# An attention and sign-weight block in groups of 512 tokens, with x and the weights laid out by the host

## The edit

The program is written anew with groups of 512 tokens (four tiles), so q and k matmuls are 512 columns wide; those of group 1 run in two halves of 256 between the stages of group 0. The host hands over x a second time transposed (`xt`), the weights in the order of the tiles, and the sign weight transposed. The softmax works on the two diagonal 64x64 blocks alone, and subtracts the maximum; there are no mask matmuls. The v bias is added when the attention product leaves PSUM, and the output bias is added to x by GpSimd. The first norm's scale is not applied: the second sum is taken of the centred tile, and its effect on the epsilon is carried into the second variance. The PSUM ring is one of four banks, with two score tiles of two banks each.

```diff
-GTOK = 256
-NG = S // GTOK
+NG = 4
+GT = 512
+RING = 4
...
+            def project_qk(c, g):
...
+                for m in range(8):
+                    if g == 0:
+                        pe.wait_ge(s_w[m], 16)
+                    b = bank((c, g, m))
+                    for k in range(NK):
+                        mm = pe.matmul(
+                            b[:, :], w[:, m * 1024 + k * 128: m * 1024 + (k + 1) * 128],
+                            xT[:, (g % 2) * 4096 + k * GT: (g % 2) * 4096 + (k + 1) * GT],
+                            start=(k == 0), stop=(k == NK - 1))
+                    mm.then_inc(s_fill, 1)
...
+            project_qk("q", 0)
+            project_qk("k", 0)
+            pe.wait_ge(s_act, EMPTIED[("k", 0, 7)])
+            scores(0)
+            pe.wait_ge(s_x[2], 16)
+            project_half("qh", 0)
+            scores(1)
+            project_half("kh", 0)
+            scores(2)
+            for i in range(4):
+                pe.wait_ge(s_wv[i], 16)
+            project_v(0)
+            project_v(1)
+            scores(3)
+            project_v(2)
+            project_v(3)
+            pe.wait_ge(s_x[3], 16)
+            project_half("qh", 1)
+            attend(0)
+            project_half("kh", 1)
+            attend(1)
...
+            project_o(0)
+            attend(2)
+            project_o(1)
+            attend(3)
+            project_o(2)
+            project_o(3)
+            pe.wait_ge(s_sign, 4)
+            for g in range(1, NG):
+                n = 4 * g
+                if g > 1:
+                    pe.wait_ge(s_x[2 + g], 16)
+                    project_qk("q", g)
+                    project_qk("k", g)
...
+                scores(n)
+                feed_forward(n - 4)
+                feed_forward(n - 3)
+                scores(n + 1)
+                feed_forward(n - 2)
+                feed_forward(n - 1)
+                scores(n + 2)
+                project_v(n)
+                project_v(n + 1)
+                scores(n + 3)
+                project_v(n + 2)
+                attend(n)
+                project_v(n + 3)
+                attend(n + 1)
+                project_o(n)
+                attend(n + 2)
+                project_o(n + 1)
+                attend(n + 3)
+                project_o(n + 2)
+                project_o(n + 3)
+            for n in range(12, 16):
+                feed_forward(n)
...
+            center(0)
+            sign(0)
+            sq1(0)
+            center(1)
+            sign(1)
+            sq1(1)
+            center(2)
+            sign(2)
+            center(3)
+            sign(3)
...
+            def subtract_max(n):
...
+                for b in range(2):
+                    r = slice(64 * b, 64 * b + 64)
+                    last = dve.tensor_reduce(m[r, :], sc[r, :, 64 * b:64 * b + 64], axis=AX.X, op=ALU.max)
+                step(last)
+                for b in range(2):
+                    r = slice(64 * b, 64 * b + 64)
+                    last = dve.tensor_tensor(
+                        ee[r, :, :], sc[r, :, 64 * b:64 * b + 64],
+                        bass.AP(mx, 64 * b * NT * H + n * H, [[NT * H, 64], [1, H], [0, 64]]), ALU.subtract)
...
+            def second_sum(n):
+
+                dve.wait_ge(s_rb, n + 1)
+                dve.wait_ge(s_sq1, n + 1)
+                add_to_residual("f", n, zsum, nm2, s_nm2)
...
+            for m in range(8):
+                load_columns(wq, wq_h, s_wq, m)
+            gp.memset(p[:, :], 0.0).then_inc(s_zero, 1)
+            for m in range(8):
+                load_columns(wk, wk_h, s_wk, m)
+            load_half(0, s_x[2])
+            load_rows(wv, wv_h, s_wv)
+            load_half(1, s_x[3])
+            load_rows(wo, wo_h, s_wo)
+            gp.dma_start(bo[:, :], bass.AP(bo_h.tensor, 0, [[0, 128], [1, D]])).then_inc(s_bo, 16)
+            for n in range(XS):
+                load_residual(n)
+            load_rows(ws, wf_h, s_wf)
```

More of the change, by code:

```diff
@@ L15, with fill_order @@
 D = 1024
-NCH = 8
+NK = 8
 H = 8
-GTOK = 256
-NG = S // GTOK
+NG = 4
+GT = 512
+NT = 16
 SCALE = float(D // H) ** -0.5
 EPS = 1e-5
[L24 to L31, removed]
+RING = 4
+XS = 6
+def fill_order():
+    out = [("q", 0, m) for m in range(8)] + [("k", 0, m) for m in range(8)]
+    out += [("qh", 0, j) for j in range(4)] + [("kh", 0, j) for j in range(4)]
+    out += [("v", t, hf) for t in range(4) for hf in range(2)]
+    out += [("qh", 1, j) for j in range(4)]
+    out += [("a", 0, hf) for hf in range(2)]
+    out += [("kh", 1, j) for j in range(4)]
+    out += [("a", 1, hf) for hf in range(2)]
+    out += [(c, t, hf) for c, t in (("o", 0), ("a", 2), ("o", 1), ("a", 3), ("o", 2), ("o", 3)) for hf in range(2)]
+    for g in range(1, NG):
+        n = 4 * g
+        if g > 1:
+            out += [("q", g, m) for m in range(8)] + [("k", g, m) for m in range(8)]
+        out += [("f", t, hf) for t in range(n - 4, n) for hf in range(2)]
+        out += [(c, n + t, hf) for c, t in (
+            ("v", 0), ("v", 1), ("v", 2), ("a", 0), ("v", 3), ("a", 1), ("o", 0), ("a", 2),
+            ("o", 1), ("a", 3), ("o", 2), ("o", 3)) for hf in range(2)]
+    out += [("f", t, hf) for t in range(12, 16) for hf in range(2)]
+    return out
+FILLS = fill_order()
+NUM = {key: n for n, key in enumerate(FILLS)}
+BY_ACT = ("q", "k", "qh", "kh", "v")
+EMPTIED = {}
+for _n, _key in enumerate(FILLS):
+    EMPTIED[_key] = sum((k[0] in BY_ACT) == (_key[0] in BY_ACT) for k in FILLS[:_n + 1])
 def build_program():
@@ L83, in build_program @@
[L83 to L105, removed]
@@ new lines, in build_program @@
+        e = sb("e", [128, 2 * 512], F32)
+        p = sb("p", [128, 2 * 1024], BF16)
+        pT = sb("pT", [128, 4 * 1024], BF16)
+        ao = sb("ao", [128, 2 * 1024], BF16)
+        xr = sb("xr", [128, XS * D], F32)
+        rb = sb("rb", [128, 2 * D], BF16)
+        rT = sb("rT", [128, 4 * D], BF16)
+        bo = sb("bo_sb", [128, D], F32)
+        junk = sb("junk", [128, D], BF16)
+        bias = sb("bias", [128, 24], F32)
+        mx = sb("mx", [128, NT * H], F32)
+        den = sb("den", [128, NT * H], F32)
@@ new lines, in build_program @@
+        rden = sb("rden", [128, NT * H], F32)
+        rsum = sb("rsum", [128, 2 * NT], F32)
+        zsum = sb("zsum", [128, 2 * NT], F32)
+        nm1 = sb("nm1", [128, NT], F32)
+        ss1 = sb("ss1", [128, NT], F32)
+        eps1 = sb("eps1", [128, NT], F32)
+        nm2 = sb("nm2", [128, NT], F32)
+        ss2 = sb("ss2", [128, NT], F32)
+        var2 = sb("var2", [128, NT], F32)
+        lnv = sb("lnv", [128, NT], F32)
+        rstd = sb("rstd", [128, NT], F32)
+        pb = [ps(f"pb{i}", [128, 512]) for i in range(RING)]
@@ L111, in build_program @@
+        psc = [ps(f"psc{i}", [128, 1024]) for i in range(2)]
+        s_fill = sem("s_fill")
         s_scores = sem("s_scores")
-        s_free0 = sem("s_free0")
-        s_ao = sem("s_ao")
+        s_act = sem("s_act")
         s_exp = sem("s_exp")
-        s_sign = sem("s_sign")
[L117 to L128, removed]
-        s_dve = sem("s_dve")
[L131 to L135, removed]
@@ new lines, in build_program @@
+        s_rb = sem("s_rb")
+        s_sq1 = sem("s_sq1")
+        s_sq2 = sem("s_sq2")
+        s_lnv = sem("s_lnv")
+        s_rstd = sem("s_rstd")
+        s_sign = sem("s_sign")
+        s_dve = sem("s_dve")
+        s_diff = sem("s_diff")
+        s_p = sem("s_p")
+        s_nm1 = sem("s_nm1")
+        s_nm2 = sem("s_nm2")
+        s_var2 = sem("s_var2")
+        s_out = sem("s_out")
+        s_step = sem("s_step")
+        s_zero = sem("s_zero")
+        s_xb = sem("s_xb")
+        s_x = [sem(f"s_x{i}") for i in range(6)]
@@ new lines, in build_program @@
+        s_wq = [sem(f"s_wq{i}") for i in range(8)]
+        s_wk = [sem(f"s_wk{i}") for i in range(8)]
+        s_wv = [sem(f"s_wv{i}") for i in range(4)]
+        s_wo = [sem(f"s_wo{i}") for i in range(4)]
+        s_wf = [sem(f"s_wf{i}") for i in range(4)]
+        s_bias = sem("s_bias")
+        s_bo = sem("s_bo")
+        s_xr = [sem(f"s_xr{i}") for i in range(XS)]
+        s_pT = [sem(f"s_pT{i}") for i in range(4)]
+        s_rT = [sem(f"s_rT{i}") for i in range(4)]
+        s_y = [sem(f"s_y{i}") for i in range(XS)]
@@ L240, in bias_row @@
                 for hf in range(2):
-                    bank = bank1()
-                    for kk in range(NCH):
+                    b = bank(("o", n, hf))
+                    for k in range(NK):
                         mm = pe.matmul(
-                            bank[0:1, 0:512], bvc[:, kk:kk + 1],
-                            wo[:, kk * D + hf * 512: kk * D + (hf + 1) * 512],
-                            start=(kk == 0), stop=(kk == NCH - 1))
-                    mm.then_inc(s_fill1, 1)
@@ L281, in ffn @@
-            def ffn(g, s):
-                pe.wait_ge(s_lfm[s], 16 * (g + 1))
-                if g == 0 and s == 0:
-                    for oc in range(NCH):
```

(204 more changed lines are left out.)

817 lines of the change are left out of this document (254 added, 563 removed).

## The program it belongs to

```python
def attn(src, Wq, bq, Wk, bk, Wv, bv, Wo, bo):      # HEAD = 8, BLOCK = 64, dk = 128
    q = (src @ Wq + bq).reshape(B, nb, 64, 8, 128)   # k and v alike
    scores = einsum('bnqhd,bnkhd->bhnqk', q, k) * 128 ** -0.5   # within a block of 64 tokens
    probs = softmax(scores, axis=-1)
    out = einsum('bhnqk,bnkhd->bnqhd', probs, v).reshape(B, S, 1024)
    return out @ Wo + bo

x = L0_attn_src                                      # (8, 2048, 1024) float32
x = layernorm(x + attn(x, ...))                      # no scale or shift, eps = 1e-5
x = layernorm(x + einsum('bsi,oi->bso', x, sign(weight)))
```

## Where the time went without the edit

| | before |
|---|---|
| median of 3 runs | 452.8 us (448.58 to 453.3) |
| time of the profiled execution | 455.81 us |
| its span, slowest core | 453.5 us (cores 444.1 to 453.5) |
| TensorE matmuls busy | 339.4 us, 75% |
| VectorE / ScalarE busy | 169.7 us, 37% / 137.7 us, 30% |
| chain that ended last | TensorE 60%, DMA 24% |
| TensorE waiting for x transposed | 52.0 us, longest 42.9 us |

### Its profile

How to read it: one execution, slowest core, us unless ns; L and a number is a source line. 1 busy time by engine, 2 the same in 40 slices (tenths; PEclk the granted TensorE clock), 3 DMA queues, 4 the chain that set the end, 5 groups by cost and what they waited for, 6 DMA issues and landing times.

```text
span 453.5 us, 6109 instructions; the slowest of 8 cores (444.1 to 453.5 us)
## 1 busy us (share of the span) xinstructions
PE 339.4 (75%) x2104; PEld 198.8 (44%) x2128; DVE 169.7 (37%) x400; ACT 137.7 (30%) x269; POOL 27.4 (6%) x44
## 2 busy tenths in 40 slices
PE   0002938947619999989999999999999999996340
PEld 0001823416503458447744854584476448442110
DVE  5000004140102662564274436616542843464332
ACT  0000512512800417232532535162335317241100
POOL 2001002100000010010001000100100000000000
PEclk9999985987867999999999999999999999998675
DMA  6999979991290465249226645751582341123002
GB/s 89 169 174 170 206 120 138 140 243 38 46 185 0 94 134 145 24 71 225 56 45 144 142 43 95 142 137 24 115 189 46 65 122 31 25 40 116 14 10 93
DMA packets 71167, 46.55 MB, mean 103 GB/s; under 512 B 59847, under 2 KB 59873, under 8 KB 71138
## 3 DMA queue, kind: packets, MB, share of 16 engines
q0 software_dynamic: 11952, 31.47, 33.8%
q1 hardware_dynamic: 59186, 14.70, 19.6%
HBM read 37.77 MB, written 8.39 MB: 102 GB/s over the span
## 4 chain that ended last, share of the span: by engine, by line
PE 60%; DMA 24%; issue 4%; ACT 3%; SPq 3%; DVE 3%; POOL 1%; DVEq 0%; ACTq 0%; POOLq 0%
PE pb L193 21%; PE pb L289 14%; PE pb L272 11%; PE pb L229 9%; DMA wk_sb<-wk 7%; DMA wo_sb<-wo 6%; DMA sws_sb<-wf 3%; DMA x_fm<-x_bf 2%; SPq L665 2%; PE psc L216 2%; PE pb L277 2%; DMA x_bf<-x 2%; PE psc L211 2%; DMA ln1fm<-ln1bf 1%; DVE sqs L489 1%
## 5 line engine op out<-in xcount | busy, mean ns | idle before, releaser
L193 PE MATMUL pb<-x_fm,wq_sb 128*128 128x256 bf16 x512 | 60.7, 282 | 52.0 <-DMA x_fm<-x_bf 52.0
L289 PE MATMUL pb<-swt_sb,ln1fm 128*128 128x512 bf16 x248 | 63.0, 412 | 24.6 <-DMA ln1fm<-ln1bf 13.3
L193 PEld LDWEIGHTS pb<-x_fm,wq_sb 128*128 128x128 bf16 x512 | 51.2, 101 | 61.0 <-issue 53.6
L272 PE MATMUL pb<-wo_sb,ao_sb 128*128 128x512 bf16 x248 | 60.1, 380 | 2.2 <-ACT ao_sb L372 1.5
L193 PE MATMUL pb<-x_fm,wk_sb 128*128 128x256 bf16 x512 | 58.7, 276 | 3.6 <-ACT k_fm L334 3.6
L229 PE MATMUL pb<-wv_sb,x_fm 128*128 128x512 bf16 x248 | 57.2, 390 | 1.4 <-issue 1.4
L334 ACT ACTIVATE q_fm<-pb,bcol 128x256 bf16<-128x256 f32 x64 | 26.7, 470 | 93.8 <-PE pb L193 93.8
L193 PEld LDWEIGHTS pb<-x_fm,wk_sb 128*128 128x128 bf16 x512 | 50.3, 99 | 10.6 <-issue 3.9
L289 PEld LDWEIGHTS pb<-swt_sb,ln1fm 128*128 128x128 bf16 x256 | 25.9, 104 | 58.1 <-issue 35.5
L482 DVE SCALAR_TENSOR_TENSOR r<-pb,ln 128x512 f32<-128x512 f32 x32 | 21.5, 689 | 77.4 <-PE pb L289 77.4
L450 DVE TENSOR_REDUCE ssum<-probsn 128x8 f32<-128x1024 bf16 x16 | 19.5, 1220 | 76.8 <-ACT probsn L360 76.8
(11 more groups left out here) (54 smaller groups left out, 195.5 us busy)
## 6 DMA issues: line engine op xcount, KB each, us to landing
x_tm<-x POOLq DMA_DIRECT2D x8, 1024.0 KB, 7.6
y<-outb POOLq DMA_DIRECT2D x7, 1024.0 KB, 6.4
x_bf<-x POOLq DMA_DIRECT2D x8, 512.0 KB, 9.1
wq_sb<-wq POOLq DMA_DIRECT2D x1, 2048.0 KB, 20.6
wk_sb<-wk POOLq DMA_DIRECT2D x1, 2048.0 KB, 33.9
wv_sb<-wv POOLq DMA_DIRECT2D x1, 2048.0 KB, 26.8
wo_sb<-wo POOLq DMA_DIRECT2D x1, 2048.0 KB, 27.2
sws_sb<-wf POOLq DMA_DIRECT2D x8, 256.0 KB, 5.9
```

Source lines behind the costliest of these rows:

```text
L193: mm = pe.matmul(bank[:, (m % 2) * GTOK:(m % 2 + 1) * GTOK], wt[:, kk * D + m * 128: kk * D + (m + 1) * 128], x_fm[:, slot * 2048 + kk * G ...
L272: pe.matmul(bank[:, 0:512], ao[:, s * 1024 + kk * 128: s * 1024 + (kk + 1) * 128], wo[:, kk * D + hf * 512: kk * D + (hf + 1) * 512], star ...
L289: mm = pe.matmul(bank[:, 0:512], ln1fm[:, kk * GTOK + s * 128: kk * GTOK + (s + 1) * 128], swt[:, kk * D + hf * 512: kk * D + (hf + 1) * 512],
```

## Forecast, written ahead of the run

Loading was taken to bound the kernel until operands arrive, then TensorE. The terms 13 + 13 + 303 (four groups) + 5 (sign-weight stall) + 9 (tail) gave 343 us; the forecast was 342 us, 80% range 325 to 362 us.

## On the chip

The kernel now needs 10.0% less time.

| | before | after |
|---|---|---|
| median | 452.53 us (448.58 to 453.3) | 407.11 us (404.89 to 412.91) |
| ratio, with 95% interval | | 0.8996 (0.891 to 0.9081) |
| profiled execution, its span | 455.81 us, 453.5 us | 405.53 us, 404.0 us |
| TensorE matmuls busy | 339.4 us, 75% | 310.2 us, 77% |
| VectorE busy | 169.7 us, 37% | 179.6 us, 44% |

The kernel became faster by 10%, 45 us. The forecast was 342 us, range 325 to 362; the time lies outside it. Medians of the later runs were taken beside other runs of the kernel before (455.15 and 457.74 us), so kernels of different calls are compared by their ratios. The medians count every run; the ratios leave out slow ones, like the 412.91 us here, in which four cores had a granted clock of 0.86 to 0.91.

The account below looks back on a forecast made before the run.

Parts of the forecast that it names:

- 3.2 us per 256 tokens: Steady stretch: removing the mask and bias-row matmuls, all TensorE time on the path, shortens a 256-token period by 3.2 us.
- 75.7 us for 512 tokens: Steady stretch: a group of 512 tokens takes 75.7 us, bounded by TensorE; four groups make 303 us.
- short stalls on the ring of four banks and on VectorE: Group 1: these stalls were taken to be roughly offset by faster x and weight loads, so no time was added.
- end at 102 us: Front: group 1's q and k, v and the output projection fill TensorE to about 102 us.
- the first q and k: Front: the first group's q and k, 28 us of TensorE work, end near 41 us.
- 5 us stall for the sign weight: After the front: the sign weight arrives near 100 us, its last sign waits for the fourth centred tile; about 5 us.
- idle over that work: Front: 13 us of TensorE idle beyond the 28 us of first q and k work, which end near 41 us.
- 9 of tail: End of the kernel: the tail, no longer ending in two serial transposes per tile, takes an estimated 9 us.
- The rival: Softmax chain, about 8 us a tile, exposed behind in-order queues for all 16 tiles: 471 us; slower given 0.02.

## Looking back

### Why the prediction was right in direction and wrong in size

**The main cause of the gain.** Two parts of the change are enough for all of it: the host hands over x and the sign weight transposed, and the mask and output-bias matmuls are gone. The kernel before with the host's layout alone (and its mask rows loaded earlier, a wait of 7.9 us before) took 429.1 us (ratio 0.941). With those matmuls left out besides, and so without the mask and the output bias in the result, it took 406.3 us (0.891); the whole change took 407.1 us (0.900), and the intervals of the two ratios overlap. What the rest of the new program wins at the front it loses again in the steady stretch. From the profiled spans, split at token 1024, the middle, where group 2 of the new kernel begins:

| | to token 1024 | from there to the end |
|---|---|---|
| before | 249.0 us | 204.5 us |
| before, with host layout | 223.7 | 205.1 |
| and mask and bias matmuls left out | 212.8 | 191.6 |
| after | 197.8 | 206.2 |

The new program is 15.0 us better than the third line up to token 1024 and 14.6 us worse after it. Of the 15.0 us, 9.0 are its first matmul: it starts at 14.8 us instead of 23.8, with wq loaded in eight pieces instead of one; the rest was not separated.

**Right: what a matmul left out is worth.** The prediction gave 3.2 us per 256 tokens for the mask and bias-row matmuls, all of it on the path. Left out of the old structure they took the period from 41.1 to 37.7 us, 3.5 us. Its 75.7 us for 512 tokens is what the old structure then took, 75.3 us.

**Wrong: the new program was given the old program's pace.** The prediction let TensorE bound the new program as it had bound the old one: it multiplied that 75.7 us by four groups, with "short stalls on the ring of four banks and on VectorE" set off against faster loads. The matmuls of a group of 512 tokens did take 75.8 us, in part by luck, since 2 us of that are a lower clock behind the stalls; but the period was 88.6 us, 12.8 of it without a matmul, in each of groups 2 and 3. Between a group's scores and its attention product, from 226.6 to 269.0 us, VectorE works 36.5 of 42.4 us, in order, while TensorE has 30.9 us of work and then waits for VectorE to empty banks.

```profile
226.60:269.00 42.40, 30.86 (x169) 14.93 (x172) 36.45 (x66) 12.85 (x28) 13.80 (x12) 0.98 0.40 118
```

Each diagonal-block operation of the new softmax covers 64 partitions and 512 columns in 0.69 us, and there are six of them besides one sum per tile, where the old softmax did one sum and one product of 1.22 us each on 1,024 columns: about 5 us a tile instead of 2.6. The two operations of the old softmax, in the kernel before:

```profile
L450 DVE TENSOR_REDUCE ssum<-probsn 128x8 f32<-128x1024 bf16 x16 | 19.5, 1220 | 76.8 <-ACT probsn L360 76.8
...
L455 DVE SCALAR_TENSOR_TENSOR probsn<-probsn,rden 128x1024 bf16<-128x1024 bf16 x16 | 19.6, 1225 | 1.9 <-DVE rden L453 0.3
```

The output bias, which the change moved to GpSimd, adds to the same stretch: VectorE instructions that run beside GpSimd's addition are held up, in group 2 by 2.0, 2.2 and 1.2 us, which is 5.3 of the 36.5 us. No run took the addition away. With groups of four tiles the softmax and the second norm of the group before fall in one half of the period, while VectorE is idle in the q and k projections of the same group (no instruction from 200 to 220 us). With the maximum left out the period was 83.5 us; with one eviction (VectorE taking an attention product out of its PSUM banks) moved ahead of the last tile's maximum instead it was 85.5; with the maximum left out and that eviction moved ahead of the last tile's normalisation, and holds in the load queue besides (told below), 78.1 us; the holds alone left it at 88.6. So both the amount of VectorE's work and its place in the queue count: the two together cut TensorE's idle time from 12.8 to 4.4 us, and about 2 us more came from the clock, which no longer fell. Whether more than four banks, or smaller groups in the new program, would do the same was not tried.

**Wrong: the front was summed by bytes and by TensorE's work.** The prediction let group 0's output projection end at 102 us; it ended at 135.8. The transposes of the probabilities, 3.1 us each when the load queue is quiet, took 20.0 to 41.1 us beside loads that, but for group 2's x, had all been issued in the first 26 us; and the next stages waited for them. With the output weight held back until the first two transposes had landed, and the residual tiles and the sign weight until the other two had, they took 3.1 to 15.0 us and the projection ended at 112.3 us, 23.5 us earlier; the 10 us still missing to 102 were not traced, but for the 3 us by which the first q and k ended late (44.1 us instead of 41). But the holds also put back 12.4 us as a longer wait for the sign weight, so that only 10.7 us were left at token 1024, and the kernel took 395.9 us (ratio 0.868). How much of that wait is the sign weight's own bytes, and how much the centred tile's transpose beside loads (12.6 us on its chain), was not separated. The forecast of a 5 us stall for the sign weight came out, 4.6 us, by luck: TensorE got to that wait 34 us later than forecast.

**Wrong: 13 us counted twice.** The idle time before the first matmul, 13 us, stood in the sum a second time as "idle over that work". The prediction's own stages end at 330 us, not 343. This slip hid part of the error: by its stages token 1024 should have begun at 155 us (102 + 5 + 48) and began at 197.8; the two periods were 26 us longer than forecast, and the last products and the tail took 28.8 us instead of 23 (14 of matmuls, 9 of tail). That is 43 + 26 + 6 = 75 us, about 404.0 - 330. Of the 43 us, 33.8 had arisen by the end of group 0's output projection, and 9.8 came behind the wait for the sign weight, in the half of group 1 that has the stalls on VectorE.

**The rival named the place, with too high a price.** It had the softmax chain exposed at 8 us for each of 16 tiles, which would have made the kernel slower, 471 us. TensorE's idle time was 12.8 us a group, so at most 3.2 us a tile were exposed, behind the in-order queues as that sentence said. It deserved a term in the sum, not a sentence beside it.

### What to carry to other kernels

Price a stretch by every engine that works in it, not by the busiest over the whole span: VectorE was at 44% of the span and yet set the pace of the half-group in which its softmax fell, where it worked 36.5 of 42.4 us. When a group is made larger, ask which engine's work is then bunched behind one point of the order. And put no bulk loads in flight beside a small transfer that the chain needs: hold them back, and look at where the held bytes are then awaited. (More buffers ahead of the transfer might do as well; no run tried it.)

### What the runs showed of the hardware

A transpose by DMA beside queued loads took 26.7 us to land, against a median of 3.1 us for the same size. The next three, each issued while an earlier one was still on its way, took 38.2, 41.1 and 20.0 us; in all, the four took 70 us, from 52.1 to 122.4 us. The first did not wait for all earlier loads to drain, since it landed at 78.7 us, while pieces of the sign weight, issued by 25.3 us, landed after 100 us. The Trainium skill, "DMA: Bandwidth & Descriptors", section "Queues, rings and completion order", says that each DMA engine takes turns between the queues that have work, a packet at a time. The trace agrees in kind: the transpose advances beside the loads, and slowly; how long a turn lasts no run here shows.

Half the partitions cost the same time: 0.69 us for 64 partitions by 512 columns on VectorE, the 0.69 us of its 128-partition instructions of 512 columns.

```profile
L498 DVE TENSOR_REDUCE mx<-psc 64x8 f32<-64x512 f32 x32 | 22.0, 688 | 108.3 <-PE psc L208 107.8
...
L542 DVE SCALAR_TENSOR_TENSOR xr<-pb,xr 128x512 f32<-128x512 f32 x64 | 43.1, 689 | 36.9 <-PE pb L245 31.7
...
L693 POOL TENSOR_TENSOR xr<-xr,bo_sb 128x1024 f32<-128x1024 f32 x16 | 37.6, 2352 | 61.9 <-DMA xr<-x 61.7
...
L519 DVE TENSOR_TENSOR p<-e,rden 64x512 bf16<-64x512 f32 x32 | 27.3, 853 | 29.3 <-DMA pT<-p 26.6
```

Beside GpSimd's additions, VectorE instructions with two inputs in SBUF took longer. The product that writes the probabilities has a mean of 0.85 us where its median is 0.69: in the timeline its pair takes 1.39 us, but 2.55 us at 258.1 us, while GpSimd adds the output bias (2.36 us from 257.0). A variance instruction of one column takes 0.16 us alone, 2.15 us beside the addition that starts at 241.9 us, and 2.32 us beside the next:

```profile
236.31 0.16 DVE L566 SCALAR_TENSOR_TENSOR var<-ss,eps 128x1 f32<-128x1 f32 x1 [0.17 <-DVE eps L563]
...
241.88 2.36 POOL L693 TENSOR_TENSOR xr<-xr,bo_sb 128x1024 f32<-128x1024 f32 x1
...
242.11 2.15 DVE L566 SCALAR_TENSOR_TENSOR var<-ss,eps 128x1 f32<-128x1 f32 x1 [0.17 <-DVE eps L563]
```

The Trainium skill, "SBUF — State Buffer", section "Who interferes with whom", says that a VectorE instruction with two inputs in SBUF contends with a GpSimd instruction that reads SBUF. The trace agrees at these three points: both variance instructions end within 0.1 us of the addition's end. No run here took the addition away.

TensorE's granted clock fell during its longer waits and came back after some work. In group 2 of the kernel after it is 1.00, the level of 2.4 GHz, from 257 to 262 us. It is 0.88 in the 6.6 us of the wait. In the 6.6 us behind the wait it is 0.60, so most of that stretch is at the lower level, 1.2 GHz, and then it is 1.00 again:

```profile
268.60:275.20 6.60, 6.54 (x25) 2.86 (x26) 2.57 (x5) 0.00 (x0) 0.00 (x0) 0.60 0.22 43
275.20:286.40 11.20, 11.09 (x63) 5.55 (x64) 7.15 (x19) 6.57 (x8) 0.00 (x0) 1.00 0.24 47
```

Sixteen matmuls of the output projection take 5.70 us in the first of these stretches, and 3.62 us in the second. With the maximum left out, the eviction moved and the holds, the longest wait in the group is 1.3 us and the clock is 1.00 throughout; its matmuls take 73.7 us instead of 75.8.
